# Where the C transposes, a state reset, a z tile and the modulation parts stand in the order of a selective-scan kernel

### Which function is being tuned?

```python
mod = (silu(c) @ wmod).reshape(4, 6, 1, 1024)          # sa, ca, ga, sb, cb, gb
h = layernorm(x) * (1 + ca) + sa
# first branch, per batch b, 512 tokens, 2048 channels, 16 states
x, z = split(h @ in_proj_w)
xc = silu(causal_conv4(x))                             # xT in tiles of 128 channels
dt_r, B, C = rmsnorm pieces of xc @ x_proj_w.T         # 64, 16, 16 columns
dt = softplus(dt_r @ dt_proj_w.T + dt_bias)
for t: hs = exp(dt[t] * A) * hs + dt[t] * B[t] * xc[t]
       y[t] = sum_n hs[:, n] * C[t, n]
y = (y + D * xc) * silu(z)
x = x + ga * (y @ out_proj_w.T)
# second branch: layernorm, logits, 50 turns of a 4x4 Sinkhorn balance, mixing, gb
```

### What was edited?

The turning of C moves on TensorE behind the dt products 2 and 3. On ScalarE the copy of C moves from behind the fourth Softplus to behind the first decay, and the reset of tiles 0 and 1 moves from behind the table load to between the third and the fourth Softplus. z tile 3 is no longer projected ahead of step 0: the z tiles made within the steps are now 3 to 15 in steps 1, 4, ... 37 instead of 4 to 15 in steps 1, 4, ... 34. The modulation parts 4 to 7 move two steps back, and their banks swap to suit.

```diff
-Z_FIRST, Z_HEAD = 4, 2
+Z_FIRST, Z_HEAD = 3, 2
 Z_STEPS = tuple(1 + 3 * i for i in range(KD - Z_FIRST))
-PART_STEPS = (20, 25, 30, 35, 38, 40, 43, 45)
-MOD_BANKS = (0, 0, 0, 0, 1, 0, 1, 0)
+PART_STEPS = (20, 25, 30, 35, 40, 42, 45, 47)
+MOD_BANKS = (0, 0, 0, 0, 0, 1, 0, 1)
...
+            for kt in range(2, GK):
+                dt_product(kt)
             for tt in range(MT):
                 mm = pe.transpose(ps[7][:, tt * 2 * N:(tt + 1) * 2 * N], nrm[R:E, M0 + tt * P:M0 + (tt + 1) * P], idn[R:E, R:E])
             mm.then_inc(s["c_turned"], 1)
-            for kt in range(2, GK):
-                dt_product(kt)
             early_z(1, 5, KH)
             for kt in range(Z_HEAD, Z_FIRST):
                 early_z(kt, 0, KH)
...
-                if kt == GK - 1:
-                    act.wait_ge(s["c_turned"], 1)
-                    act.activation(ccm[:], ps[7][:, 0:MT * 2 * N].rearrange("p (q c) -> p q c", q=MT), ACT.Copy).then_inc(s["c_done"], 1)
+                if kt == 2:
+                    reset_state(0, 2)
             act.preload_act_table_set("exp_and_others")
             for step in range(STEPS):
                 g, n = divmod(step, N)
-                if step == 0:
-                    reset_state(0, 2)
-                elif n == 0:
+                if step and n == 0:
                     reset_state(GK * g, GK)
                 decay(step, 0)
                 if step == 0:
+                    act.wait_ge(s["c_turned"], 1)
+                    act.activation(ccm[:], ps[7][:, 0:MT * 2 * N].rearrange("p (q c) -> p q c", q=MT), ACT.Copy).then_inc(s["c_done"], 1)
                     copy_z(0)
                     copy_z(1)
                     reset_state(2, 2)
```

More of the change, by code:

```diff
@@ L695, in _, with reset_state @@
             act.preload_act_table_set("softplus")
+            def reset_state(kt, tiles):
+                act.wait_ge(s["u_done"], (kt + tiles) // 2)
+                column = dt_sb[:, kt:kt + tiles, M0:M0 + 1]
+                act.activation(column, column, ACT.Identity, bias=flags[:, 1:2]).then_inc(s["dt_ready"], tiles)
             def first_softplus(kt):
@@ L749, in copy_mod @@
                                bias=1.0 if m // 2 == 2 else 0.0).then_inc(s["mod_ev"], 1)
[L751 to L755, removed]
             def decay(step, j):
```

### What did one profiled run look like?

How to read it: one execution, slowest core, us unless ns; L and a number is a source line. 1 busy time by engine, 2 the same in 40 slices (tenths; PEclk the granted TensorE clock), 3 DMA queues, 4 the chain that set the end, 5 groups by cost and what they waited for, 6 DMA issues and landing times. The chain is left out here.

```text
span 630.0 us, 6453 instructions; the slowest of 8 cores (624.6 to 630.0 us)
## 1 busy us (share of the span) xinstructions
PE 461.5 (73%) x1866; PEld 288.6 (46%) x1866; DVE 521.0 (83%) x1153; ACT 335.9 (53%) x546; POOL 380.6 (60%) x169
## 2 busy tenths in 40 slices
PE   2489799999899797996789987783687788340004
PEld 0367477775656455554465542343343344340003
DVE  3687754433899698998799999999999979699997
ACT  2312322226789899889789799884444411230002
POOL 0636533201999787897699997997787700097000
PEclk9999899998899798999799998986899999575557
DMA  7998512101623221345258267581244210000001
GB/s 197 330 316 240 186 46 97 67 1 52 184 84 84 85 84 67 85 124 177 50 201 264 66 221 283 206 262 53 67 151 134 82 52 0 0 2 1 1 1 67
DMA packets 25238, 73.47 MB, mean 117 GB/s; under 512 B 4003, under 2 KB 4643, under 8 KB 24116
## 3 DMA queue, kind: packets, MB, share of 16 engines
q1 hardware_dynamic: 25204, 73.07, 36.2%
HBM read 71.98 MB, written 1.08 MB: 116 GB/s over the span
## 5 line engine op out<-in xcount | busy, mean ns | idle before, releaser
L902 POOL TENSOR_TENSOR vy<-u_sb,bbc 128x1024 f32<-128x1024 f32 x128 | 303.2, 2400 | 80.1 <-DVE hring L1037 41.7
L1037 DVE TENSOR_TENSOR_SCAN hring<-bank_pair,vy 128x512 f32<-128x512 f32 x256 | 292.9, 1202 | 20.9 <-ACT bank_pair L768 9.1
L768 ACT ACTIVATE bank_pair<-dt_sb,alog 128x512 f32<-128x512 f32 x256 | 177.3, 693 | 67.2 <-DVE hring L1037 65.5
L494 PE MATMUL bank<-idn,hring 128*128 128x128 f32 x512 | 75.1, 294 | 58.3 <-DVE hring L1037 58.0
L494 PEld LDWEIGHTS bank<-idn,hring 128*128 128x128 f32 x512 | 60.7, 149 | 96.4 <-DVE hring L1037 92.3
L399 PE MATMUL bank<-hT_part,w_parts 128*128 128x512 f32 x384 | 98.7, 412 | 5.4 <-POOL hT_part L881 4.4
L508 PE MATMUL bank<-tmp,idn 128*128 128x512 f32 x192 | 96.8, 629 | 2.2 <-DVE zth L1056 2.2
L399 PEld LDWEIGHTS bank<-hT_part,w_parts 128*128 128x128 f32 x384 | 73.1, 192 | 28.3 <-issue 6.1
L874 POOL TENSOR_TENSOR w_parts<-wring,w_parts 128x1024 fp32r<-128x1024 f32 x16 | 38.5, 2418 | 55.4 <-DVE w_parts L972 34.6
L744 ACT ACTIVATE tmp<-bank,ccm 128x512 f32<-128x512 f32 x96 | 65.1, 678 | 6.0 <-PE bank L494 6.0
L575 PE MATMUL bank<-wring,z_sb 128*128 128x512 f32 x128 | 57.7, 598 | 1.7 <-DVE z_sb L1076 1.7
(11 more groups left out here) (153 smaller groups left out, 514.8 us busy)
## 6 DMA issues: line engine op xcount, KB each, us to landing
wring<-in_w_in SPq DMA_DIRECT2D x32, 512.0 KB, 4.8
wring<-in_w_mod SPq DMA_DIRECT2D x32, 512.0 KB, 6.1
bbc<-b_rows SPq DMA_DIRECT2D x63, 256.0 KB, 3.9
dt_sb<-in_w_mod_cols SPq DMA_DIRECT2D x8, 1024.0 KB, 14.7
wring<-in_w_out SPq DMA_DIRECT2D x16, 512.0 KB, 3.4
vy<-in_x SPq DMA_DIRECT2D x4, 512.0 KB, 9.5
u_sb<-in_x SPq DMA_DIRECT2D x1, 1024.0 KB, 9.5
out_y<-hT SPq DMA_DIRECT2D x2, 512.0 KB, 3.0
```

The source lines that it names most:

```text
L494: mm = pe.transpose(ps[4 + tt][:, j * P:(j + 1) * P], hring[:, (GK * step + j) % HR, M0 + tt * P:M0 + (tt + 1) * P], idn[:])
L768: act.activation(ps[6 + i % 2][:], dt_sb[:, kt, :], ACT.Exp, scale=alog[:, kt, n:n + 1]).then_inc(s["da_ready"], 1)
L902: pool.tensor_tensor(vy[:, i % VR:i % VR + 2], u_sb[:, kt % UR:kt % UR + 2], b, ALU.mult).then_inc(s["v_ready"], 1)
L1037: dve.tensor_tensor_scan(hring[:, i % HR], ps[6 + i % 2][:], vslot(i), 0.0, ALU.mult, ALU.add).then_inc(s["scan_done"], 1)
```

### How long did it take before?

| what | value |
|---|---|
| time, median of 3 runs | 633.66 us (633.3 to 633.69) |
| the profiled execution's own time, its span | 631.78 us, 630.0 us |
| spans of the eight cores | 624.6 to 630.0 us |
| DVE busy | 521.0 us (83%) |
| PE busy | 461.5 us (73%) |
| POOL busy | 380.6 us (60%) |
| ACT busy | 335.9 us (53%) |
| scans (L1037), 256 of them | 292.9 us busy, 1202 ns each |
| decays (L768), 256 of them | 177.3 us busy, 693 ns each |
| first scan starts | 158.85 us |

### What happened to the run time?

The edit cost 0.56% of the run time.

| | before | after |
|---|---|---|
| time, median of 5 runs | 633.66 us (633.08 to 634.44) | 636.83 us (635.8 to 638.15) |
| ratio to before | | 1.0056, interval 1.0032 to 1.0079 |
| the profiled execution's own time, its span | 631.78 us, 630.0 us (core 5) | 636.83 us, 635.0 us (core 0) |
| spans of the eight cores | 624.6 to 630.0 us | 624.5 to 635.0 us |
| PE busy, DVE busy | 461.5, 521.0 us | 478.4, 521.7 us |

Slower by 0.56% (some 3.5 us by this ratio, 3.2 us between the two medians), where 1.8 us less was forecast. VectorE does the same work; it stands longer.

What follows compares the result with a forecast made beforehand. VectorE's chain of 256 scans was taken to set the end, so only gaps in it count. Terms -0.55 - 1.6 + 0.4 gave about -1.8 us: 631.9 us, range 630.6 to 633.5.

Steps and rivals of the forecast that it cites:

- The earlier first scan: Start of VectorE's scans: copy of C, reset and C transposes leave the chain; 0.75 us forward, 0.2 back, net 0.55 us gained.
- The gap of 1.69 us ahead of the seventh scan: Without z tile 3 ahead of step 0, the seventh decay waits only for the fifth scan; 1.6 us gained.
- A fuller step 40 on ScalarE: Step 40 now copies a z tile (0.39) and a modulation row half on ScalarE; perhaps 0.3 us lost.
- a like wait falls on step 47: The modulation part's wait for weights, 2.79 us and hidden in step 40, falls on step 47; 0 to 0.5 us lost.
- The strongest way to the other side: Late modulation parts hold the states' turning 3 to 4 us in steps 42 and 47, ring fills: 635 us; slower: 0.10.

### Why was the prediction wrong?

The measured outcome is a loss of 0.56% (1.0056, 1.0032 to 1.0079), 636.83 against 633.66 us; forecast was 631.9 us, range 630.6 to 633.5. The main cause is the late modulation parts, and in them TensorE's wait for weights in step 47, behind which VectorE stood for up to 4.7 us. With nothing changed but the parts' steps and banks the kernel took 1.0077 of the time of before (1.0055 to 1.0099). With the change complete and only three of the last part's four weight loads left out it took 0.9979 (0.9962 to 0.9997). In both traces the same six cores had a granted TensorE clock of 0.81 in the last scan steps, and the longest span fell from 635.0 to 629.4 us, so that clock is not the main cause.

- The earlier first scan, forecast 0.55 us. Right in the trace: it starts 5.0 to 6.3 us behind the first u product, against 5.6 to 6.9 before. But moving C and the reset alone showed no gain (1.0011, 0.9996 to 1.0027), because the seventh scan still waits for z tile 3, for 1.75 us on one core. This term pays only together with the next one. The sum had both, so adding them was no error.
- The gap of 1.69 us ahead of the seventh scan, forecast to go for 1.6 us. Right in kind: it is gone in the trace. With z tile 15 left out and the parts at their old steps the whole start brought 0.24% (0.9976, 0.9955 to 0.9996), about 1.5 us where 2.15 were forecast for the two terms. The trace after the change shows where some of it goes, a new gap of 0.92 us ahead of a scan at 174 us; from the first u product to the sixteenth scan the stretch fell from 26.8 to 26.0 us on the cores where it was longest. The z tile was never moved alone.
- A fuller step 40 on ScalarE, forecast 0.3 us. Near: the 13 scans ahead of step 41 took 14.92 us on every core instead of 14.72 to 14.73. No run shows which of the added instructions did it.
- The failed step: "a like wait falls on step 47, just ahead of steps that leave TensorE room: 0 to 0.5 us". The sum took 0.1 us of it. The wait was seen and its place was named, but even the upper end was wrong by a factor of nine: VectorE stood 4.69 us on the slowest core, and 2.8 to 4.7 us on four of eight. Three things were missed.
  - First, the room, by which the last two parts stand apart. In the kernel before, VectorE's gate product of step 43 (1.70 us) stands between the scans of steps 43 and 44, so the turning of step 45 came that much later, and TensorE had 7.8 us from the end of one part to the next (400.83 to 408.61 us); at steps 45 and 47 nothing stands between them and it is ready after 6.1 us (408.67 to 414.80). The part could start 10.2 us behind the issue of its loads on the two slowest cores. That 1.7 us of room is not all: at the old place the loads took 8.7 to 9.2 us on the three cores that waited for them (up to 1.45 us), at the new one 9.0 to 10.2 us on the four cores that stopped. They came in at a lower rate there: 143 to 356 GB/s in windows of 1 us from 412 to 419 us on core 0, against 385 to 422 GB/s from 408 to 412 us on core 4, which did not stop. Why the rate was lower stayed open. With that gate product moved to step 46 the changed kernel went from 1.0056 to 1.0014 (0.9993 to 1.0036) and VectorE's longest stop there to 0.71 us.
  - Second, the consumer. From step 48 on VectorE itself adds up the turned states, and it wants those of step 48 two scans (2.4 us) into step 49; up to there it needs TensorE only to free a ring of eight states. In the kernel before, waits for weights of up to 4.87 us in step 40 lay beside 5.03 us of u products on VectorE, and VectorE stopped for 0.47 us behind the longest of them. With the gate product moved to step 46 in the kernel before, TensorE waited 2.40 us in step 45 on a core where that product took 1.81 us, and VectorE did not stop. "Steps that leave TensorE room" is true of TensorE's load and says nothing of how soon its result is wanted.
  - Third, the clock: standing 4.15 us for the weights took TensorE's granted clock from 1.00 to 0.50, and the part took 3.64 instead of 1.92 us. By the Trainium skill, page "TensorE: Matmul & The Clock Gate", section "Part 1: The HAM clock gate (the "warmup" mystery)", the array clock sinks to its low level when the engine has been idle; by that rule the trace agrees, with 1.00 ahead of the wait and 0.50 behind it.
- The strongest way to the other side was written down as 635 us, turning held up by 3 to 4 us in steps 42 and 47. Its time was close and its way half right: the hold happened in step 47 alone, and it reached VectorE through its adding up of the states, not through a full ring. In step 42 no core shows a wait in its trace; step 41's 5 us of u products on VectorE lie between the parts of 40 and 42. The chance of 0.10 for a slower kernel was too low for a wait whose length had been read and whose cover had not been checked.
- Not in the sum at all: the granted clock of the output stage. In the trace after the change six cores have 0.81 from about 463 us on, and the slowest core takes 124.1 us from its last scan to its end, against 121.1 us at 1.00 before (cores 6 and 7 of the same execution, at 1.00, are at 121.0). It is not made by the change alone: of the pairs of neighbouring cores (0 and 1, 2 and 3, and so on), 27 of 168 fell under a mean clock of 0.88 in 42 runs of the kernel before, but 15 of 20 in the changed kernel and 10 of 16 with the late parts alone. In a first set of runs of the kernel before, the median was 631.8 us where no pair had it and 633.2 us where at least one did (13 and 10 runs). Without the last loads it was 13 of 40, with the gate product moved in the changed kernel 14 of 48. So it came more often with the stall, and where it came the time was longer by some 1.4 us, or 2.3 by a second set (630.9 us in 6 runs without, 633.3 us in 13 with). What brings it about stayed open.

The sum as measured: 1.5 us gained by the start (parts at their old steps, z tile 15 left out), 4.9 us lost by the late parts alone (0.77%), together 3.4 us slower, where 3.5 us (0.56%) were measured. Leaving out the last loads gives back the same 4.9 us. How they divide between the wait, the half clock right behind it and the 0.81 at the end stayed open.

### What carries over to other kernels?

When a filler is moved in an in-order engine's list, price it by two intervals read from the trace: from the issue of what it waits for to its arrival, and from the moment at which it holds the engine to the moment at which somebody wants the next result of that engine. A wait that cost nothing at its old place was covered by something (here a gate product and a pair of u products on VectorE); look for that cover at the new place. And where a gap stands behind another on one chain and waits for something else, closing the first one alone pays nothing: the second grows by as much.

### What did the runs show of the hardware that was not expected?

- A third granted clock, 0.81, between 0.50 and 1.00, in the last scan steps, on pairs of cores: in the trace of the moved start alone cores 4 and 5 had it in 470 to 490 us, core 6 of the same die had 1.00.

```profile
core 4: us, PE busy (x) PEld busy (x) DVE busy (x) ACT busy (x) POOL busy (x), PEclk, DMA share, GB/s
470.00:490.00 20.00, 18.90 (x59) 9.78 (x60) 20.00 (x22) 9.95 (x15) 16.39 (x8) 0.81 0.64 127
...
core 6: us, PE busy (x) PEld busy (x) DVE busy (x) ACT busy (x) POOL busy (x), PEclk, DMA share, GB/s
470.00:490.00 20.00, 15.02 (x58) 7.93 (x58) 20.00 (x22) 9.48 (x15) 15.57 (x8) 1.00 0.50 127
```

The same page and section of the Trainium skill knows a peak-current limiter at 13/16 of the clock (0.81) that takes the whole die. The figure agrees with the trace; "the whole die" does not, here it took two of a die's four cores. No run shows whether it is that limiter.

- The time of one VectorE product depends on when it starts beside GpSimd's: the 128x1024 gate product took 1.2 us in steps 27 and 52 and 1.2 to 1.7 in step 43, but 1.8 to 4.5 in step 46. It reads both inputs from SBUF, as GpSimd's vy product of 2.4 us does. First the kernel before in step 27 (core 0), then the kernel before with the gate product in step 46 (core 3):

```profile
312.98 1.20 DVE L1063 TENSOR_TENSOR z_sb<-zth,z_sb 128x1024 f32<-128x1024 f32 x1
313.21 3.20 POOL L902 TENSOR_TENSOR vy<-u_sb,bbc 128x1024 f32<-128x1024 f32 x1 [1.64 <-DVE hring L1037]
```

```profile
405.87 4.67 POOL L902 TENSOR_TENSOR vy<-u_sb,bbc 128x1024 f32<-128x1024 f32 x2
407.12 4.50 DVE L1063 TENSOR_TENSOR z_sb<-zth,z_sb 128x1024 f32<-128x1024 f32 x1
```

Where VectorE's product started first, it took 1.20 us and GpSimd's 3.20 us. Where it started within GpSimd's, it ended 1.1 us behind the second of them (410.54 to 411.62), so it seems to have waited for both, while they kept their 2.3 us each. The Trainium skill, page "SBUF — State Buffer", section "Who interferes with whom", says that such a pair contends; these rows agree. No run here took GpSimd's work away to show it by itself.
